# Top-100 attention: two thresholds picked by a product with a one-hot table and a sum, in place of an accumulating operation each

## The chip, the cores and the metric

One core of a Trainium2 chip runs the whole program in one launch. The metric is the device time of an execution in microseconds (us). A core has five engines that run their own instruction streams side by side and wait for each other through semaphores: TensorE (PE: matmuls, with PEld for the loading of weights), VectorE (DVE), ScalarE (ACT), GpSimd (POOL) and SyncE (SP, which only issues transfers here).

## The reference, cut to what matters

The model is a two-layer audio tower: a tokenizer, an attention with a top-k mask, a mixture of experts, a second (linear) attention and a second mixture. The change lies in the first attention:

```python
B, N, C = x.shape                      # 16, 250, 192; 12 heads of 16
attn = jnp.einsum('bhnd,bhmd->bhnm', q, k) * SCALE
kth = jax.lax.top_k(attn, 100)[0][..., -1:]        # the 100th largest score of each row
attn = jnp.where(attn >= kth, attn, -jnp.inf)
attn = jax.nn.softmax(attn, axis=-1)
out = jnp.einsum('bhnm,bhmd->bhnd', attn, v)
```

All values are float32.

## The kernel before

The work of the first attention is cut into 48 units (16 batches of 3 groups of heads). A unit has four heads, each with 250 rows of scores in two halves of 125 partitions: eight tiles of 125 x 250, handled as four pairs, s = 0 to 3.

The 100th largest score of a row isn't found by sorting. A threshold near it is refined by three counts on ScalarE (L940) with small steps on VectorE (`a_steps`). Then VectorE counts how many scores lie at or above the threshold (`numbers`, L1271), and `ranks` (L1277, L1278) turns the count into `rank`: the place that the wanted score takes among the largest ones below the threshold, 0 to 15. `squares`, `farthest` and `outside` test whether a rank lies outside this window of 16; a flag then sends the unit to an exact fallback (`a_full`), whose code is jumped over while the flag is 0.

`a_top` does the rest for one pair of tiles, two halves at a time: a mask takes away the scores at or above the threshold (L1341), MAX8 finds the eight largest of what is left (L1346), MATCH_REPLACE8 removes them (L1350), and a second MAX8 finds the next eight (L1354). Now `m16` holds the 16 candidates in order. The pick (L1359), once for each half, compares a table 0 to 15 (`iota`) with the tile's rank, multiplies by `m16` and accumulates: the sum is the one candidate at the wanted place, and goes to `kth`. L1368 keeps the exponentials (`e_sb`, from ScalarE) of the scores at or above `kth`. TensorE transposes them (L596) and multiplies them with the values (L610).

The units run as a software pipeline in periods (`a_period`). In one period VectorE runs `a_top` four times for the unit that is five periods old, and puts small pieces of work for other units into its gaps, as a list of five callables `beside`: behind the mask, the first MAX8, the replacement, the second MAX8 and the pick. The pieces are the steps of the thresholds (at s = 0), the start of a new unit (s = 1), the counts and the ranks (s = 2) and the flag's test (s = 3: `squares` behind the mask, `farthest` behind the first MAX8, `outside` behind the replacement, nothing behind the second MAX8 and the pick).

Order on VectorE is that of the program. Results that a later instruction of the same engine reads are guarded by a chain of counted semaphores: `mark` counts an instruction, `wait()` holds the engine until all marked ones are done, `wait(but=1)` until all but the last are. `top`, `short` and `full` are three such chains.

Of the kernel before, what the change touches and what calls it, by code (L numbers as in the profile page):

```python
# [15 lines left out]
ALU = mybir.AluOpType  # L16
ACT = mybir.ActivationFunctionType
AX = mybir.AxisListType

B = 16  # L20
P = 125
# [10 lines left out]
TOPK = 100  # L32
# [27 lines left out]
UT = 2 * UH  # L60
# [33 lines left out]
def ge(eng, sem, value):  # L94

    if isinstance(value, int) and value <= 0:
        return
    eng.wait_ge(sem, value)
# [52 lines left out]
def build(nc, d, out):  # L151
    with ExitStack() as ctx:
        def sb(name, shape):
            return ctx.enter_context(nc.sbuf_tensor(name, shape, F32))

        def sem(name):
# [7 lines left out]
        w = {name: sb("w_" + name, list(ap.shape)) for name, ap in d.items()  # L164
             if name not in ("frames", "btok", "d_1", "d_2", "b_bd", "c_qk", "b_g", "b_u")}
# [8 lines left out]
        late = sb("late", [128, 2 * 128 * T1 + T1 * C])  # L174
# [5 lines left out]
        def own(shape, area=arena):  # L180

            n = int(np.prod(shape[1:]))
            at[0] += n
            assert at[0] <= area.shape[1], (at[0], area.shape)
            v = area[0:shape[0], at[0] - n:at[0]]
            names = "abcde"[:len(shape) - 1]
            if len(names) == 1:
                return v
            sizes = {k: x for k, x in zip(names, shape[1:])}
            return v.rearrange(f"p ({' '.join(names)}) -> p {' '.join(names)}", **sizes)  # L190
# [46 lines left out]
        above = own([P, UT], late)  # L237
        way = own([P, UT], late)
        off = own([P, 3, UT], late)
        picked = own([P, 2, 16], late)  # L240
        rank = own([P, 2, UT], late)
        m16 = own([P, 2, 16], late)
        m8 = own([P, 8], late)
        kth = own([P, 2, 2], late)
# [851 lines left out]
        def _(dv):  # L1096
# [8 lines left out]
            def carry(at=4):  # L1105

                dv.memset(carrier[0:1, at:at + 1], 0.0)
# [57 lines left out]
            top, short, full = Chain(dv, top_step), Chain(dv, short_step), Chain(dv, full_step)  # L1165
# [93 lines left out]
            def a_rank(u):  # L1259


                n, ub = u[3:]
                m = n_par(u)
                mid = (WINDOW - 1) / 2.0

                def numbers(two):
                    if two == 0:
                        dv.wait_ge(step_set, n + 3)
                        carry(6)
                    for t in (2 * two, 2 * two + 1):  # L1270
                        short.mark(dv.tensor_scalar(mk[:, m, t, :], s_sb[:, ub, t, 0:N],  # L1271
                                                    thr[:, (m + 4) % 2, 3, t:t + 1], None, ALU.is_ge, ALU.add,
                                                    accum_out=above[:, t:t + 1]))

                def ranks():
                    short.wait()
                    short.mark(dv.tensor_scalar(off[:, 0, :], above, -1.0, TOPK - 1.0 - mid, ALU.mult, ALU.add))  # L1277
                    short.mark(dv.tensor_scalar(rank[:, m, :], above, -1.0, TOPK - 1.0, ALU.mult, ALU.add))  # L1278

                def squares():  # L1280
                    short.wait()
                    short.mark(dv.tensor_tensor(off[:, 1, :], off[:, 0, :], off[:, 0, :], ALU.mult))

                def farthest():
                    short.wait()
                    short.mark(dv.tensor_reduce(off[:, 2, 0:1], off[:, 1, :], AX.X, ALU.max))

                def outside():
                    short.wait()
                    dv.tensor_scalar(bad[:], off[:, 2, 0:1], (WINDOW / 2) ** 2, None,  # L1290
                                     ALU.is_ge).then_inc(bad_set, 1)

                return [lambda two=two: numbers(two) for two in range(4)], (ranks, squares, farthest, outside)

            def a_flag(u):
# [5 lines left out]
            def a_full(u):  # L1301

                n, ub = u[3:]
                m = n_par(u)
                dv.wait_ge(bad_read, n + 1)
                carry()
                dv.reg_load(flag, badi[0:1, 0:1])
                with dv.If_ne(flag, 0):  # L1310
                    with dv.Fori(0, UT) as t:
                        full.start()
                        full.link(dv.tensor_copy(work[:, 0, :], s_sb[:, ub, bass.ds(t, 1), 0:N]))
                        with dv.Fori(0, ROUNDS - 1):
                            full.start()
                            full.link(dv.max(m8[:], work[:, 0, :]))
                            full.link(dv.match_replace(work[:, 0, :], m8[:], work[:, 0, :], -BIG))
                        full.start()
                        full.link(dv.max(m8[:], work[:, 0, :]))

                        at = (TOPK - 1) % 8
                        full.link(dv.tensor_scalar(mk[:, m, bass.ds(t, 1), :].rearrange("p o n -> p (o n)"),
                                                   s_sb[:, ub, bass.ds(t, 1), 0:N].rearrange("p o n -> p (o n)"),
                                                   m8[:, at:at + 1], None, ALU.is_gt))
                    full.start()
                    full.link(dv.memset(rank[:, m, :], 0.0))

            def nothing():

# [2 lines left out]
            def a_top(u, s, beside):  # L1332

                after_mask, after_max, after_replace, after_max2, after_pick = beside
                if not u:
                    for piece in beside:
                        piece()
                    return
                n, ub = u[3:]
                m = n_par(u)  # L1340
                top.mark(dv.scalar_tensor_tensor(work, mk[:, m, 2 * s:2 * s + 2, :], -BIG,  # L1341
                                                 s_sb[:, ub, 2 * s:2 * s + 2, 0:N], ALU.mult, ALU.add))
                after_mask()
                top.wait()
                for half in (0, 1):
                    top.mark(dv.max(m16[:, half, 0:8], work[:, half, :]))  # L1346
                after_max()
                for half in (0, 1):
                    top.wait(but=1)
                    top.mark(dv.match_replace(work[:, half, :], m16[:, half, 0:8], work[:, half, :], -BIG))  # L1350
                after_replace()
                for half in (0, 1):
                    top.wait(but=1)
                    top.mark(dv.max(m16[:, half, 8:16], work[:, half, :]))  # L1354
                after_max2()
                for half in (0, 1):
                    t = 2 * s + half
                    top.wait(but=1)
                    top.mark(dv.scalar_tensor_tensor(picked[:, half, :],  # L1359
                                                     w["iota"][:], rank[:, m, t:t + 1], m16[:, half, :],  # L1360
                                                     ALU.is_equal, ALU.mult, accum_out=kth[:, s % 2, half:half + 1]))
                after_pick()
                dv.wait_ge(e_set, UH * n + s + 1)
                ge(dv, pt_ps, UH * n + s - 1)
                for half in (0, 1):
                    t = 2 * s + half
                    top.wait(but=1 - half)
                    ins = dv.scalar_tensor_tensor(p_sb[:, s % 2, half, :], s_sb[:, ub, t, 0:N],  # L1368
                                                  kth[:, s % 2, half:half + 1], e_sb[:, s, half, :],
                                                  ALU.is_ge, ALU.mult)  # L1370
                ins.then_inc(p_set, 1)
# [309 lines left out]
```

## Time and profile before

| | |
|---|---|
| Time, median of 3 runs (range) | 2747.17 us (2743.49 to 2749.01) |
| Time of the profiled execution | 2747.71 us |
| Its span, from the first to the last instruction | 2745.9 us |
| TensorE matmuls busy | 2251.8 us (82%) |
| VectorE busy | 1849.6 us (67%) |
| ScalarE busy | 1338.4 us (49%) |
| GpSimd busy | 258.6 us (9%) |

The profile is of one execution. The shares are means over stages with different limits, so the stage with the changed lines is to be read by itself. In a timeline each row is an instruction, or several alike behind each other, with its start, its duration and its line of the program; a duration in brackets is the time for which the engine sat idle before it, and what ended that. Instructions of VectorE are pipelined, so that one can start before the one ahead has ended.

### The profile page before, as it was taken

Reading aid. Unit: us, or ns where it says so; the run is one execution under the profiler, and the core shown is the slowest. Engines: PE = TensorE matmul, PEld = TensorE weight load, DVE = VectorE, ACT = ScalarE, POOL = GpSimd, SP = SyncE. Lnnn points to the kernel's source line nnn. Section 1 sums busy time; section 2 is a strip of 40 time slices with the busy share of each in tenths; the row PEclk is TensorE's granted clock in tenths of the full one; section 3 lists DMA queues with packets and bytes.
Section 4 is the critical chain, followed back from the end, with each engine's and each line's share of the span. In section 5 each row is a group of like instructions: output and inputs, shape, how many; then the busy total and the mean of one; then the engine's idle time right before and its main releaser. Section 6 shows DMA issues by size and latency. Waiting matters only on the chain. (4 is left out here: it accounts for less than half of the span.)

```text
span 2745.9 us, 41131 instructions
## 1 busy us (share of the span) xinstructions
PE 2251.8 (82%) x11650; PEld 1888.2 (69%) x11650; DVE 1849.6 (67%) x7260; ACT 1338.4 (49%) x3978; POOL 258.6 (9%) x449
## 2 busy tenths in 40 slices
PE   7567767776677677775589999998999799999999
PEld 3456666665566566664467777777888688888888
DVE  3389999999999999999656666663444233333333
ACT  2588778777877787886223323321111122222222
POOL 0100000000000000000012122110000011111110
PEclk9866767666776676665599999999999799999999
DMA  4000000000000000000200000000000000000000
GB/s 110 0 1 1 1 1 1 1 0 1 1 1 1 1 1 1 1 1 1 70 1 0 0 0 0 0 2 1 0 0 1 1 4 7 6 6 6 6 6 10
DMA packets 8919, 17.27 MB, mean 6 GB/s; under 512 B 1910, under 2 KB 7772, under 8 KB 8284
## 3 DMA queue, kind: packets, MB, share of 16 engines
q1 hardware_dynamic: 5920, 12.28, 1.7%
q10 hardware_dynamic: 2848, 3.46, 0.4%
q14 instruction: 115, 0.94, 0.1%
q8 instruction: 36, 0.59, 0.1%
HBM read 12.27 MB, written 3.07 MB: 6 GB/s over the span
## 5 line engine op out<-in xcount | busy, mean ns | idle before, releaser
L940 ACT ACTIVATE late<-arena,late 125x250 bf16<-125x250 f32 x1152 | 562.8, 500 | 57.3 <-DVE late L1255 57.3
L1490 DVE TENSOR_TENSOR pair<-pair,arena 128x500 f32<-128x500 f32 x192 | 172.8, 906 | 356.0 <-PE bank L731 298.9
L596 PE MATMUL bank<-w_ident,late 125*125 125x125 f32 x768 | 194.5, 397 | 225.4 <-DVE late L1368 225.2
L610 PEld LDWEIGHTS bank<-vaug,late 125*125 125x125 f32 x1536 | 266.0, 253 | 129.7 <-ACT late L950 117.1
L610 PE MATMUL bank<-vaug,late 125*125 125x17 f32 x1536 | 257.4, 305 | 89.1 <-ACT late L950 89.1
L596 PEld LDWEIGHTS bank<-w_ident,late 125*125 125x125 f32 x768 | 153.4, 279 | 238.3 <-DVE late L1368 237.8
L576 PE MATMUL bank<-late 128*125 128x251 f32 x768 | 289.6, 518 | 22.9 <-POOL late L438 20.8
L731 PE MATMUL bank<-late,pair 128*125 128x192 f32 x1536 | 274.9, 332 | 0.2 <-DVE pair L1490 0.2
L731 PEld LDWEIGHTS bank<-late,pair 128*125 128x125 f32 x1536 | 246.6, 187 | 30.8 <-issue 21.2
L1035 ACT ACTIVATE pair<-bank 128x500 f32<-128x500 f32 x192 | 104.0, 585 | 294.2 <-PE bank L709 273.7
L940 ACT ACTIVATION_READ_ACCUMULATOR late<-arena,late 125x1 f32 x1152 | 228.1, 198 | 0.0
L576 PEld LDWEIGHTS bank<-late 128*125 128x125 f32 x768 | 184.1, 264 | 51.4 <-POOL late L438 23.5
L1030 ACT ACTIVATE arena<-bank,w_b_bg 128x250 f32<-128x250 f32 x192 | 81.9, 467 | 236.0 <-PE bank L709 222.4
L1468 DVE SCALAR_TENSOR_TENSOR arena<-arena 128x250 f32<-128x250 f32 x192 | 88.9, 463 | 149.9 <-ACT arena L1030 127.9
L923 ACT COPY arena<-bank 125x502 f32<-125x502 f32 x192 | 110.2, 576 | 158.0 <-PE bank L576 157.5
L701 PE MATMUL bank<-xT,late 128*128 128x250 f32 x768 | 182.0, 381 | 0.0
L958 ACT ACTIVATE late<-arena,late 125x250 f32<-125x250 f32 x384 | 173.3, 505 | 0.7 <-issue 0.4
L1368 DVE SCALAR_TENSOR_TENSOR late<-arena,late 125x250 f32<-125x250 f32 x384 | 167.4, 477 | 2.5 <-DVE late L1359 1.9
L1271 DVE TENSOR_SCALAR_CACHE_REDUCE pair<-arena,late 125x250 bf16<-125x250 f32 x384 | 164.0, 465 | 0.0
L731 PE MATMUL bank<-w_b_d,pair 128*125 128x192 f32 x768 | 153.0, 339 | 9.8 <-DVE pair L1478 9.8
L701 PEld LDWEIGHTS bank<-xT,late 128*128 128x128 f32 x768 | 143.2, 193 | 13.0
L1350 DVE MATCH_REPLACE8 late<-late 125x250 f32<-125x250 f32 x384 | 151.8, 403 | 0.0
(171 smaller groups left out, 4478.7 us busy)
## 6 DMA issues: line engine op xcount, KB each, us to landing
out_h<-osb ACTq DMA_DIRECT2D x16, 187.5 KB
late<-in_d SPq DMA_DIRECT2D x1, 2304.0 KB, 13.8
arena<-in_frames SPq DMA_DIRECT2D x1, 1562.5 KB
late<-in_d SPq DMA_DIRECT2D x1, 1536.0 KB, 7.3
w_b_d<-in_b_d SPq DMA_DIRECT2D x1, 1152.0 KB
w_a_qk<-in_a_qk SPq DMA_DIRECT2D x1, 768.0 KB
w_b_g<-in_b_g SPq DMA_DIRECT2D x1, 768.0 KB
w_b_u<-in_b_u SPq DMA_DIRECT2D x1, 768.0 KB
```

The lines of the kernel that those rows point to most:

```text
L576: ins = pe.matmul(bank[2 + s % 2][0:P, half * (N + 1):(half + 1) * (N + 1)], qz[:, qk_slot(u), s, half * P:half * P + P], qk[:, qk_slot(u) ...
L596: ins = pe.transpose(bank[4][0:P, kh * N + half * P:kh * N + half * P + P], p_sb[:, s % 2, half, kh * P:kh * P + P], ident[0:P, 0:P])
L610: ins = pe.matmul(bank[5][0:P, at:at + VW], pT[:, s % 2, kh, half * P:half * P + P], vaug[:, p, kh, UH * g + s, :], start=kh == 0, stop=kh ...
L701: pe.matmul(bank[UP[slot % 4]][:, i * N:(i + 1) * N], whole[i][:, at:at + 128], xT[:, p, 0, :], start=i == 0, stop=False, skip_group_check ...
L731: ins = pe.matmul(D[0:P, half * C:(half + 1) * C], hid[:, s % 2, i, half * P:half * P + P], wd, start=(m == 1 and s == 0 and i == 0 and ha ...
L923: sc.copy(s_sb[:, ub, 2 * s:2 * s + 2, :].rearrange("p t n -> p (t n)"), bank[2 + s % 2][0:P, 0:2 * (N + 1)]).then_inc(s_set, 1)
L940: ins = sc.activation(junk[:, t, :], s_sb[:, ub, t, 0:N], ACT.Sign, bias=thr[:, (n_par(u) + k + 1) % 2, k, t:t + 1], scale=-1.0, accum_out ...
L958: ins = sc.activation(e_sb[:, s, half, :], s_sb[:, ub, t, 0:N], ACT.Exp, bias=nmx[:, ub, t:t + 1], scale=float(DH) ** -0.5)
L1271: short.mark(dv.tensor_scalar(mk[:, m, t, :], s_sb[:, ub, t, 0:N], thr[:, (m + 4) % 2, 3, t:t + 1], None, ALU.is_ge, ALU.add, accum_out=ab ...
L1350: top.mark(dv.match_replace(work[:, half, :], m16[:, half, 0:8], work[:, half, :], -BIG))
L1368: ins = dv.scalar_tensor_tensor(p_sb[:, s % 2, half, :], s_sb[:, ub, t, 0:N], kth[:, s % 2, half:half + 1], e_sb[:, s, half, :], ALU.is_ge ...
L1490: dv.tensor_tensor(hid[:, s % 2, :, :], gl[:, s % 2, :, :], c, ALU.mult).then_inc(hid_set[1], 1)
```

## The change

`rank` is kept for one unit, not two, since it is used up at once: behind `squares`, one comparison of `iota`, repeated for eight tiles, with the eight ranks, each repeated 16 times, writes the table `hot` for the unit (eight rows of 16, with a 1 at the wanted place). In `a_top` the two accumulating operations become one product of `m16` with the two rows of `hot` and one sum over the last axis that writes both thresholds. The product waits for both of the second MAX8, the sum for the product, and the first half of L1368 for the sum; before, the first of each two waited for all results but the last. The fallback sets `hot` with two memsets where it set `rank` with one.

```diff
-        rank = own([P, 2, UT], late)
+        rank = own([P, UT, 1], late)
+        hot = own([P, 2, UT, 16], late)
...
-                    short.mark(dv.tensor_scalar(rank[:, m, :], above, -1.0, TOPK - 1.0, ALU.mult, ALU.add))
+                    short.mark(dv.tensor_scalar(rank[:, :, 0], above, -1.0, TOPK - 1.0, ALU.mult, ALU.add))

                 def squares():
                     short.wait()
                     short.mark(dv.tensor_tensor(off[:, 1, :], off[:, 0, :], off[:, 0, :], ALU.mult))
+                    short.mark(dv.tensor_tensor(hot[:, m], w["iota"][:].rearrange("p (o k) -> p o k", o=1).to_broadcast([P, UT, 16]),
+                                                rank[:].to_broadcast([P, UT, 16]), ALU.is_equal))
...
                     full.start()
-                    full.link(dv.memset(rank[:, m, :], 0.0))
+                    full.link(dv.memset(hot[:, m], 0.0))
+                    full.link(dv.memset(hot[:, m, :, 0:1], 1.0))
...
                 after_max2()
-                for half in (0, 1):
-                    t = 2 * s + half
-                    top.wait(but=1)
-                    top.mark(dv.scalar_tensor_tensor(picked[:, half, :],
-                                                     w["iota"][:], rank[:, m, t:t + 1], m16[:, half, :],
-                                                     ALU.is_equal, ALU.mult, accum_out=kth[:, s % 2, half:half + 1]))
+                top.wait()
+                top.mark(dv.tensor_tensor(picked, m16[:], hot[:, m, 2 * s:2 * s + 2, :], ALU.mult))
+                top.wait()
+                top.mark(dv.tensor_reduce(kth[:, s % 2, :], picked, AX.X, ALU.add))
                 after_pick()
                 dv.wait_ge(e_set, UH * n + s + 1)
                 ge(dv, pt_ps, UH * n + s - 1)
                 for half in (0, 1):
                     t = 2 * s + half
-                    top.wait(but=1 - half)
+                    if half == 0:
+                        top.wait()
                     ins = dv.scalar_tensor_tensor(p_sb[:, s % 2, half, :], s_sb[:, ub, t, 0:N],
```

## Rows read from the trace of the kernel before

**Rows 1.** Page, part 2: VectorE's busy tenths in 40 slices of the span.
```profile
DVE  3389999999999999999656666663444233333333
```

**Rows 2.** Busy time by engine (and instructions), granted clock, from 200 to 1200 us.
```profile
200.00:1200.00 1000.00, 718.80 (x3251) 627.46 (x3250) 948.95 (x4430) 790.35 (x2693) 66.68 (x195) 0.70 0.00 1
```

**Rows 3.** Waits, 200 to 1200 us: who <- whom, total us, times, longest us.
```profile
PE bank L596 <- DVE late L1368: 183.2, 81, 6.4
DVE carrier L1107 <- issue: 43.1, 46, 3.3
DVE late L1368 <- DVE late L1359: 1.9, 6, 0.3
```

**Rows 4.** Timelines of ScalarE and VectorE in a late period: ScalarE's last count, VectorE's memset.
```profile
1291.56 0.49 ACT L940 ACTIVATE late<-arena,late 125x250 bf16<-125x250 f32 x1
...
1307.51 0.06 DVE L1107 MEMSET carrier<- 1x1 f32 x1 [0.62 <-issue]
```

**Rows 5.** Timeline of VectorE, start of s = 3: mask, square, the MAX8 pair.
```profile
701.65 0.67 DVE L1341 SCALAR_TENSOR_TENSOR late<-pair,arena 125x500 f32<-125x500 bf16 x1
702.24 0.16 DVE L1282 TENSOR_TENSOR late<-late 125x8 f32<-125x8 f32 x1
702.36 0.74 DVE L1346 MAX8 late<-late 125x8 f32<-125x250 f32 x2
```

**Rows 6.** Timeline of VectorE, first unit: ranks, square, farthest, each waiting for the last.
```profile
144.35 0.17 DVE L1278 TENSOR_SCALAR late<-late 125x8 f32<-125x8 f32 x1
144.55 0.17 DVE L1282 TENSOR_TENSOR late<-late 125x8 f32<-125x8 f32 x1
144.75 0.16 DVE L1286 TENSOR_REDUCE late<-late 125x1 f32<-125x8 f32 x1
```

**Rows 7.** VectorE by line and shape, 0 to 1350: busy us, mean ns, idle before.
```profile
L1178 DVE TENSOR_REDUCE late<-arena 125x8 f32<-125x2000 f32 x48 | 107.1, 2231 | 15.0 <-issue 15.0
...
L1139 DVE TENSOR_TENSOR hb<-h,bank 125x384 f32<-125x384 f32 x15 | 8.2, 550 | 0.7
```

**Rows 8.** The pick's line alone: least, median and longest duration in ns.
```profile
L1359 DVE SCALAR_TENSOR_TENSOR late<-w_iota,late x384: 213/229/452, 158.0 to 1343.1; 125x16 f32<-125x16 f32 x192
```

**Rows 9.** Timeline of VectorE, end of s = 3: MAX8 pair, two picks, L1368.
```profile
703.91 0.73 DVE L1354 MAX8 late<-late 125x8 f32<-125x250 f32 x2
704.56 0.22 DVE L1359 SCALAR_TENSOR_TENSOR late<-w_iota,late 125x16 f32<-125x16 f32 x1
...
704.71 0.23 DVE L1359 SCALAR_TENSOR_TENSOR late<-w_iota,late 125x16 f32<-125x16 f32 x1
704.86 0.09 DVE L1359 DVE_READ_ACCUMULATOR late<-w_iota,late 125x1 f32 x1
704.92 0.87 DVE L1368 SCALAR_TENSOR_TENSOR late<-arena,late 125x250 f32<-125x250 f32 x2
```

**Rows 10.** The same stretch of s = 0.
```profile
712.29 0.73 DVE L1354 MAX8 late<-late 125x8 f32<-125x250 f32 x2
...
713.02 0.23 DVE L1359 SCALAR_TENSOR_TENSOR late<-w_iota,late 125x16 f32<-125x16 f32 x1
...
713.42 0.86 DVE L1368 SCALAR_TENSOR_TENSOR late<-arena,late 125x250 f32<-125x250 f32 x2
```

**Rows 11.** The same stretch of s = 1.
```profile
718.62 0.74 DVE L1354 MAX8 late<-late 125x8 f32<-125x250 f32 x2
...
719.33 0.23 DVE L1359 SCALAR_TENSOR_TENSOR late<-w_iota,late 125x16 f32<-125x16 f32 x1
...
719.72 0.87 DVE L1368 SCALAR_TENSOR_TENSOR late<-arena,late 125x250 f32<-125x250 f32 x2
```

**Rows 12.** The same stretch of s = 2, from the first pick on.
```profile
700.42 0.23 DVE L1359 SCALAR_TENSOR_TENSOR late<-w_iota,late 125x16 f32<-125x16 f32 x1
...
700.88 0.86 DVE L1368 SCALAR_TENSOR_TENSOR late<-arena,late 125x250 f32<-125x250 f32 x2
```

**Rows 13.** Timeline of VectorE, end of a batch's statistics: idle time in brackets.
```profile
707.88 0.17 DVE L1117 COPY mv<-mvb 125x4 f32 x1 [0.15 <-DVE mvb L1115]
```

## The prediction, made before the changed kernel ran

> **What bounds the kernel now.** I read the 40 slices of the page first. The first attention layer is the stretch in which VectorE's digits stand at 9 [rows 1], from about 140 to 1350 us, 44% of the span. The stage table then asks how full VectorE is in there: 949 us of the 1000 between 200 and 1200, against 719 for TensorE's matmuls and 790 for ScalarE [rows 2]. The changed lines lie in this stage alone. The list of waits says who follows whom: TensorE's transposes (L596) wait 183 us of that stretch for VectorE's L1368, the masked exponentials that come right behind the pick, while VectorE itself waits 43 us in 46 pieces at a small memset and 1.9 us in 6 pieces ahead of L1368, and for nothing else of note [rows 3].
>
> Are those 43 us slack in which VectorE waits for others? The memset stands right behind the read of the flag and its branch, at the top of a period, and ahead of a wait for ScalarE's counts. In a late period the memset is still 0.62 us late, although ScalarE's last count had begun 16 us before it [rows 4]. So I read most of this idle time as the cost of the branch itself: it stays whatever else happens. VectorE sets the pace, and what one of the 48 units gains or loses on it shows 48 times in the end.
>
> **How VectorE chains instructions.** Two readings carry the sum. Without a wait, an instruction starts about 0.08 us before the one ahead of it ends: the 0.67 us mask starts at 701.65 and the square behind it at 702.24 [rows 5]. With a wait for the instruction just ahead it starts after the end: 144.35 + 0.17 = 144.52 and the next at 144.55; 144.55 + 0.17 = 144.72 and the next at 144.75 [rows 6]; the mask ends at 702.32 and MAX8, which waits for it, starts at 702.36 [rows 5]. I take a gap of 0.035 us. A full wait on the neighbour thus costs about 0.115 us over no wait, if nothing stands between.
>
> **The change, part by part.** There are 48 units of four tile pairs (s = 0 to 3).
>
> **Durations.** No product of 32 elements, sum of 32 or comparison of 128 stands in this trace. The 8-element product takes 0.16 us [rows 5], the 384-element L1139 550 ns [rows 7], so 1.04 ns an element: 0.185 us for 32 and 0.285 us for 128. The sum takes 0.16 us over 8 [rows 6] and 2231 ns over 2000 [rows 7], the same slope: 0.185 us for 32.
>
> **The pick.** Before, each half was one accumulating instruction (median 229 ns, x384) [rows 8] with an accumulator read behind it, and each waited only for the result before the last one, so that the first started while the second MAX8 still ran. After, the product waits for the second MAX8, the sum for the product, and L1368 for the sum. At s = 3, with nothing beside it, the MAX8 pair ends at 703.91 + 0.73 = 704.64; the product would start at 704.675, the sum 0.22 later (0.185 + 0.035), L1368 another 0.22 later, at 705.115. It started at 704.92 [rows 9]. Loss 0.195. At s = 0 MAX8 ends at 713.02, product 713.055, L1368 713.495 against 713.42 [rows 10]. Loss 0.075: the small instruction that stood between the pick and L1368 now runs in the shadow of the sum. At s = 1, by the same steps, MAX8 ends at 719.36, L1368 at 719.835 against 719.72 [rows 11]. Loss 0.115. At s = 2 four counts stand between MAX8 and the pick and two instructions (ranks) behind it, so both outer waits are covered. Product 700.42, sum 700.64, ranks until 700.64 + 0.105 + 0.08 + 0.08 = 700.905 against 700.88 [rows 12]. Loss 0.025.
>
> Sum 0.41 us a unit, 19.7 us. The cover is the neighbours' work: without it each of the 192 pairs would lose the 0.195 of s = 3, 37 us in all.
>
> **The one-hot table** is made once a unit, at s = 3, between the mask and MAX8. MAX8 waits there for the mask anyway, which covers only 702.32 to 702.36. The comparison starts at 702.32, and MAX8 follows 0.08 before its end, at 702.525 instead of 702.36 [rows 5]: loss 0.165, 7.9 us in all. Its operands are repeated reads; at half the time per element the loss is 4.8 us, at twice 14. The next instruction that waits for the table, the farthest distance, stands behind two MAX8 and waits no longer.
>
> **Edits at nothing:** the rank written once instead of twice (same instruction L1278), the two memsets of the fallback (not executed while the flag is 0; the branch that skips them is there already), and the second half of L1368, whose wait only goes. No DMA and no other queue is touched. Behind L1368 wait TensorE's transposes and ScalarE's copies; both come later by the same amount and already wait for VectorE.
>
> Sum: 27.6 us. The profiled execution took 2747.7 us, a span of 2745.9 and 1.8 around it, and is 0.5 above the median of 2747.2. 2747.7 + 27.6 = 2775.3. The six waits of 0.31 us ahead of L1368 [rows 3] may swallow a part, at most 1.9; I predict 2774.5 us.
>
> What could shift this: a first pick instruction of s = 2 sometimes takes up to 452 ns in place of 229 [rows 8]; if the product or the sum are held up likewise once more per unit, that is 0.22 us x 48 = 11 us more, 2785. If the product and the sum took only the 0.16 us that 8 elements take, each pair would lose 0.05 less, 0.2 a unit, 10 us: 2765.
>
> **The rivals.**
>
> **Waits cost nothing (faster).** Place: the two waits inside the pick and the one ahead of it. If the next instruction can start 0.08 before the end all the same, a pair takes 2 x 0.105 = 0.21 instead of the 0.30 that two picks take (704.56 to 704.71 is 0.15) [rows 9]: -0.09 x 192 = -17.3, with the table +7.9: 2738 us. It turns from loss to gain where the waits expose under 0.05 us a pair (4 x 0.09 - 0.165 = 0.195 a unit); I have 0.19 a pair. For it: half of the neighbours do cover waits, as at s = 2. Against it: every waited pair in rows 5 and 6. Chance 6%.
>
> **Each instruction holds the engine for its whole duration, waited or not (faster still).** Then only instruction time counts: gone are 8 x (0.23 + 0.09) = 2.56 us a unit [rows 8, 9], new are 4 x 0.37 + 0.285 = 1.765, so -0.8 x 48 = -38: 2709 us. Against it: the overlap of 0.08 in rows 5 and 9, and the 0.15 between two picks that take 0.23. Chance 3%. This is what a page of the Trainium skill speaks for: VectorE: DVE Perf Modes says under "The DRAIN you can't avoid" that a semaphore after each operation costs nothing extra, and under "Rules for kernel authors" to minimise the number of operations, not of semaphores. By that rule this change (16 instructions a unit out, 9 in) should win. The trace disagrees for small instructions: 0.08 us apart without a wait, 0.20 with one [rows 5, 6]. The same section adds that an operation which is not held starts earlier, and that is what the rows show.
>
> **Absorbed (same).** If the 43 us ahead of the memset were a wait for ScalarE's counts [rows 3], about 0.9 us a period, the 0.58 us a unit would come out of it: 2747. Against it is the late period above [rows 4]. Chance 4%.
>
> **Dearer waits.** One waited instruction, L1117 behind its statistics, started 0.15 us after the end of what it waited for, not 0.035 [rows 13]. With that gap each of s = 0, 1 and 3 loses 3 x 0.115 more and s = 2 about 0.19: 1.2 x 48 = 59 more, 2834. Against it: the small product and sum in rows 6 are the same kinds of instruction as the new ones, and their gap is 0.03. Chance 5%.
>
> **How the numbers follow.** The forecast, a loss of 0.4 to 0.8 us a unit, has 82%. Its own bounds are 2765 and 2785; the table's two ends (3 us less, 6 more) widen them to a range of 2762 to 2791, which leaves the rivals and a little of the forecast out. About 0.2%, 5.5 us, is what a measurement of this kernel can tell from no change. Faster: 6 + 3 = 9%. Same: 4% and 1% for a forecast cut short, 5%. Slower: 86%.
>
> **What would show it.** In the changed profile the sum should start 0.21 to 0.23 us after the product, at s = 3 L1368 0.21 to 0.23 after the sum and about 0.47 after the end of MAX8; the comparison should take 0.28 us and push MAX8 at s = 3 from 0.71 to 0.87 us after the mask's start. VectorE's idle time ahead of the product, the sum and L1368 should be new and sum to some 15 us. The stage should be some 27 us longer and all that lies behind it as long as before. The prediction is wrong if the idle time at the top of a period shrinks instead, if the product starts before MAX8 ends, or if another engine's wait takes the loss.

## The result, and the profile after

| | before | after |
|---|---|---|
| Median of 4 runs (range) | 2747.38 us (2743.49 to 2749.01) | 2787.40 us (2784.72 to 2788.14) |
| Profiled execution, its span | 2747.71, 2745.9 | 2787.33, 2782.8 |

The ratio is 1.0145, with a 95% interval of 1.0129 to 1.0161: 40 us slower. The prediction was 2774.5 us, 27 slower, with a range up to 2791. Of the executions below, one of the kernel before (2782 us) and one with a copy added (3683 us) ran at a lower granted clock, 0.81 and 0.55 where the others had 0.83 to 0.85, and are left out.

The loss lies in the stage that was named. The last unit's attention results are divided on VectorE at 1384.38 us of the span after, and were at 1348.01 before: 36.4 of the 36.9 us. From there to the end both take 1398. The other 3 of the 40 us lie outside the span: around it are 4.5 us in the profiled execution after, 1.8 before, and the trace doesn't show why. The forecast's 27.6 is to be held against 36.9. The stage table after [for rows 2] and the list of waits [for rows 3], both from 200 to 1200 us (columns as there):

```profile
200.00:1200.00 1000.00, 698.23 (x3161) 606.18 (x3162) 936.70 (x4040) 770.02 (x2618) 63.85 (x190) 0.70 0.00 1
```
```profile
PE bank L597 <- DVE late L1371: 219.9, 88, 6.1
...
DVE carrier L1108 <- issue: 40.8, 45, 1.1
...
DVE late L1371 <- DVE late L1363: 3.1, 6, 0.5
```

VectorE is busy for 937 us of the 1000 where it had 949, and runs 4040 instructions there instead of 4430. TensorE waits longer for the masked exponentials (L1371 now, L1368 before): 220 us, not 183. The idle time at the top of a period is what it was (40.8 us in 45 pieces, 43.1 in 46 before): it absorbed nothing, as one expects of a branch's cost and not of a wait for ScalarE. So VectorE still sets the pace, does less, and stands still more. Where, the groups by line and the timeline say. The first fence has the three new instructions, with busy us, mean ns and the idle time before them, and L1371; the second is VectorE's fourth pair (s = 3) of an ordinary period, start, duration, line, to be held against rows 5 and 9. The idle time ahead of the three is 1.8 + 6.5 + 13.2 = 21.5 us, where some 15 was forecast.

```profile
L1371 DVE SCALAR_TENSOR_TENSOR late<-arena,late 125x250 f32<-125x250 f32 x378 | 164.4, 476 | 13.2 <-DVE late L1363 3.1
...
L1361 DVE TENSOR_TENSOR late<-late 125x32 f32<-125x32 f32 x189 | 37.3, 197 | 1.8
L1363 DVE TENSOR_REDUCE late<-late 125x2 f32<-125x32 f32 x189 | 35.2, 186 | 6.5
...
L1284 DVE TENSOR_TENSOR late<-w_iota,late 125x128 f32<-125x128 f32 x48 | 13.7, 286 | 0.0
```
```profile
745.78 0.67 DVE L1345 SCALAR_TENSOR_TENSOR late<-pair,arena 125x500 f32<-125x500 bf16 x1
746.37 0.16 DVE L1283 TENSOR_TENSOR late<-late 125x8 f32<-125x8 f32 x1
746.45 0.29 DVE L1284 TENSOR_TENSOR late<-w_iota,late 125x128 f32<-125x128 f32 x1
746.65 0.73 DVE L1350 MAX8 late<-late 125x8 f32<-125x250 f32 x2
...
748.20 0.73 DVE L1358 MAX8 late<-late 125x8 f32<-125x250 f32 x2
748.96 0.19 DVE L1361 TENSOR_TENSOR late<-late 125x32 f32<-125x32 f32 x1
749.19 0.19 DVE L1363 TENSOR_REDUCE late<-late 125x2 f32<-125x32 f32 x1
749.51 0.87 DVE L1371 SCALAR_TENSOR_TENSOR late<-arena,late 125x250 f32<-125x250 f32 x2
```

Three of the four steps are as forecast. MAX8 follows the mask after 0.87 us, not 0.71. The product starts 0.76 us after the MAX8 pair, 0.03 behind its end. The sum starts 0.23 us after the product. But L1371 starts 0.32 us after the sum, where 0.22 was forecast: the sum ends at 749.38, and 0.13 us pass, not 0.035. Over all 192 pairs of both timelines, the mean time from a pair's mask to its L1368 (L1371) changed like this, in us:

| pair | forecast | measured | of it up to the product | from the product (first pick) on |
|---|---|---|---|---|
| s = 0 | +0.075 | +0.161 | +0.038 | +0.123 |
| s = 1 | +0.115 | +0.217 | +0.057 | +0.160 |
| s = 2 | +0.025 | -0.043 | +0.002 | -0.045 |
| s = 3, with the table | +0.360 | +0.457 | +0.273 | +0.184 |
| a unit | +0.575 | +0.792 | | |
| 48 units | 27.6 | 38.0 | | |

### The profile page after: what moved, and what is told of

Same layout as the page of the kernel before. It is cut to its first block and busy times, and to the rows that moved or that the text cites. A ratio compares the mean times of both kernels' runs of the same rounds, so it can differ in the third digit from the quotient of the medians.

```text
span 2782.8 us, 40795 instructions
## 1 busy us (share of the span) xinstructions
PE 2255.9 (81%) x11650; PEld 1888.1 (68%) x11650; DVE 1869.8 (67%) x6924; ACT 1340.5 (48%) x3978; POOL 257.2 (9%) x449
## 5 line engine op out<-in xcount | busy, mean ns | idle before, releaser
L1371 DVE SCALAR_TENSOR_TENSOR late<-arena,late 125x250 f32<-125x250 f32 x384 | 167.0, 476 | 13.6 <-DVE late L1363 3.1
```

## The experiments

In all of them the kernel before ran on the same chip, with medians from 2747.3 to 2748.7 us; a ratio is to that.

**The waits for the other engines, first.** Behind the sum VectorE meets two waits for other engines: `e_set` (ScalarE's exponentials are there) and `pt_ps` (TensorE has transposed an earlier pair). Do they cost the 0.1 us?

```diff
                 after_max2()
+                dv.wait_ge(e_set, UH * n + s + 1)
+                ge(dv, pt_ps, UH * n + s - 1)
                 top.wait()
                 top.mark(dv.tensor_tensor(picked, m16[:], hot[:, m, 2 * s:2 * s + 2, :], ALU.mult))
                 top.wait()
                 top.mark(dv.tensor_reduce(kth[:, s % 2, :], picked, AX.X, ALU.add))
                 after_pick()
-                dv.wait_ge(e_set, UH * n + s + 1)
-                ge(dv, pt_ps, UH * n + s - 1)
```

> The changed kernel, with VectorE's two waits for the other engines (for ScalarE's exponentials and for TensorE's transposes) moved from behind the sum to ahead of the product. In the changed kernel L1371 starts 0.32 us after the sum's start, where 0.22 was forecast. Theory A, these two waits stand behind the sum in VectorE's stream and cost the 0.1 us there: the distance falls to 0.22 to 0.25, 192 pairs x 0.08 = 15 us, 2772 us. Theory B, the sum's result comes late, and theory C, L1371 is late in taking a scalar that was just written: the distance stays at 0.32, 2787 us.

Measured: 2777.2 us, ratio 1.0113 (1.0099 to 1.0126), 10 us under the changed kernel (7.0 by the spans). VectorE's timeline of that run, s = 3:

```profile
716.86 0.73 DVE L1358 MAX8 late<-late 125x8 f32<-125x250 f32 x2
717.73 0.19 DVE L1363 TENSOR_TENSOR late<-late 125x32 f32<-125x32 f32 x1
717.95 0.18 DVE L1365 TENSOR_REDUCE late<-late 125x2 f32<-125x32 f32 x1
718.18 0.87 DVE L1371 SCALAR_TENSOR_TENSOR late<-arena,late 125x250 f32<-125x250 f32 x2
```

L1371 now follows the sum by 0.23 us, as theory A says; B and C fall. But the product starts 0.87 us after MAX8, not 0.76: the 0.1 us went with the two waits. Only at s = 2, where the product's own wait had been met long before, nothing came back (0.246 + 0.322 us from product to L1371 became 0.247 + 0.247). So the two waits cost something where the instruction's own wait blocks, and nothing where it doesn't.

**A copy between sum and L1371.** This separates what is late.

```diff
+                top.wait()
+                top.mark(dv.tensor_copy(kcopy[:, s % 2, :], kth[:, s % 2, :]))
...
-                                                  kth[:, s % 2, half:half + 1], e_sb[:, s, half, :],
+                                                  kcopy[:, s % 2, half:half + 1], e_sb[:, s, half, :],
```

> The changed kernel, with a small copy of the two thresholds between the sum and L1371, which reads the copy. It waits for the sum and L1371 waits for it; the two waits for the other engines stand ahead of the copy. Theory A (those two waits) and theory B (the sum's result comes late): the copy starts 0.32 us after the sum, and L1371 starts 0.04 us after the copy's end. Theory C (L1371 is late behind whatever writes its scalar): the copy starts 0.22 us after the sum, and L1371 0.13 us after the copy's end. In all of them a pair is some 0.17 to 0.2 us longer, 192 x 0.19 = 36 us, about 2823 us.

Measured: 2816.6 us (2823 expected), ratio 1.0225 (1.0128 to 1.0323). VectorE, s = 1:

```profile
724.43 0.18 DVE L1364 TENSOR_REDUCE late<-late 125x2 f32<-125x32 f32 x1
724.53 0.16 DVE L1199 SCALAR_TENSOR_TENSOR late<-late 125x8 f32<-125x8 f32 x1
724.75 0.17 DVE L1369 COPY late<-late 125x2 f32<-125x2 f32 x1
724.95 0.87 DVE L1374 SCALAR_TENSOR_TENSOR late<-arena,late 125x250 f32<-125x250 f32 x2
```

The copy, which now stands behind the two waits, is 0.32 us behind the sum; the instruction that reads the copied scalars starts 0.03 us after the copy's end. A just-written scalar isn't what makes L1371 late. With the run before it, only A is left.

**The waits at the mask.** The instruction stream says what is special about them. For s = 3 in the changed kernel the program has, on VectorE (register arithmetic left out):

```
TensorReduce     waits for: top_step >= 35
EventSemaphore   waits for: top_step >= 36, pt_ps
TensorScalarPtr  waits for: e_set                 (L1371)
```

L1371 carries only the wait for ScalarE. The wait that really blocks, `top_step >= 36` for the sum, is in a wait instruction of its own ahead of it. The Trainium skill (Perfetto Trace Analysis, Identifying Dependency Chains) says that such EventSemaphore instructions may be put in ahead of an instruction that waits for several engines; the stream above agrees.

What one costs is measured here. The trace has the wait instructions too, though the timelines leave them out: in the fourth pair shown for the changed kernel one starts at 749.41, 0.04 us behind the sum's end, takes 0.05 us, and L1371 starts 0.095 us after its start. Register arithmetic for the two waits' numbers is no rival: it runs at 749.20, beside the sum, and the last eleven units, whose code has none there, show 0.32 us too. The next kernel gives both waits to the mask of the same pair, which has no wait of its own on this chain:

```diff
+                dv.wait_ge(e_set, UH * n + s + 1)
+                ge(dv, pt_ps, UH * n + s - 1)
                 top.mark(dv.scalar_tensor_tensor(work, mk[:, m, 2 * s:2 * s + 2, :], -BIG,
...
                 after_pick()
-                dv.wait_ge(e_set, UH * n + s + 1)
-                ge(dv, pt_ps, UH * n + s - 1)
```

> The changed kernel, with the two waits for the other engines moved up to the mask (L1345 of the changed kernel) of the same pair, which has no wait of its own on VectorE's chain. With the waits moved to the product, L1371 followed the sum by 0.22 us, but the product came 0.07 to 0.10 us later behind MAX8, except at s = 2, where its own wait had long been met. Theory A, made narrower: an instruction with several waits gets a separate wait instruction ahead of it, and a wait that really blocks costs 0.09 us more there than on the instruction itself; where nothing blocks it costs nothing. Then sum to L1371 is 0.22, MAX8 to product 0.77, and the mask starts no later: 0.08 + 0.105 + 0.075 + 0.145 = 0.405 us a unit, 19 us under the changed kernel, 2768 us. Rival, two more waits cost 0.09 us wherever they stand: the mask starts 0.09 us later behind L1371 and the time stays near 2777 to 2787.

Measured: 2763.7 us, ratio 1.0051 (1.0037 to 1.0066), 24 us under the changed kernel (21.6 by the spans). VectorE, s = 1:

```profile
729.37 0.74 DVE L1360 MAX8 late<-late 125x8 f32<-125x250 f32 x2
730.02 0.15 DVE L1194 SCALAR_TENSOR_TENSOR late<-late 125x8 f32<-125x8 f32 x1
730.14 0.19 DVE L1363 TENSOR_TENSOR late<-late 125x32 f32<-125x32 f32 x1
730.37 0.19 DVE L1365 TENSOR_REDUCE late<-late 125x2 f32<-125x32 f32 x1
730.48 0.16 DVE L1198 SCALAR_TENSOR_TENSOR late<-late 125x8 f32<-125x8 f32 x1
730.60 0.87 DVE L1371 SCALAR_TENSOR_TENSOR late<-arena,late 125x250 f32<-125x250 f32 x2
731.38 0.67 DVE L1347 SCALAR_TENSOR_TENSOR late<-pair,arena 125x500 f32<-125x500 bf16 x1
```

The product is 0.77 us behind MAX8, the sum and L1371 follow at 0.23 each, and the next mask, which now has the two waits, is 0.78 us behind L1371, as it was (0.79). The waits cost nothing there; only a period's first mask is 0.04 us later behind the last L1371 (mean 2.99 us, 2.95 in the changed kernel). The six longer stops ahead of L1371 in the list of waits (3.1 us in 1000) are not in it either. The rival falls.

**The same in the kernel before.** Only the two waits moved to the mask, as above.

> The kernel before, with the two waits for the other engines moved up to the mask in the same way; picks and all else as they were. Theory A: before, the extra cost shows only at s = 3, where nothing stands behind the pick, 0.06 us between the accumulator read and L1368, and in the six gaps of 0.31: 48 x 0.06 + 1.9 = 4.8 us less, 2742.5 us. Against it the fifth run then shows what the change costs without this term: 2768 - 2742.5, 25 us, which is close to the forecast's 27.6. Rival (waits cost wherever they stand): 2747 or a little above.

Measured: 2745.0 us, ratio 0.9986 (0.9977 to 0.9995). VectorE, s = 3, against rows 9:

```profile
702.95 0.73 DVE L1356 MAX8 late<-late 125x8 f32<-125x250 f32 x2
703.59 0.22 DVE L1361 SCALAR_TENSOR_TENSOR late<-w_iota,late 125x16 f32<-125x16 f32 x1
...
703.89 0.09 DVE L1361 DVE_READ_ACCUMULATOR late<-w_iota,late 125x1 f32 x1
703.89 0.87 DVE L1368 SCALAR_TENSOR_TENSOR late<-arena,late 125x250 f32<-125x250 f32 x2
```

L1368 starts with the second accumulator read, no longer 0.06 us behind it. This is the fastest of all kernels run, and its gain is 0.05 to 0.23%. Without the cost of the extra wait instruction on either side, the change loses 2763.7 - 2745.0 = 18.7 us (by the spans 2761.2 - 2741.7 = 19.5).

**The change's waits on the old picks.** Is that remainder waiting, or the price of product, sum and table? On top of the kernel just shown:

```diff
                 for half in (0, 1):
                     t = 2 * s + half
-                    top.wait(but=1)
+                    top.wait(but=half)
                     top.mark(dv.scalar_tensor_tensor(picked[:, half, :],
...
-                    top.wait(but=1 - half)
+                    if half == 0:
+                        top.wait()
```

> The kernel before with the waits for the other engines at the mask (the sixth run, 2745 us), and with the change's two outer waits put on the old picks: the first pick waits for both of the second MAX8 and the first half of L1368 for both picks. No table, no product, no sum. If the change loses by waits that are exposed, and not by what product and sum take, this must lose about as much: the first pick 0.12, 0.06 and 0.04 us later at s = 3, 1 and 0, L1368 0.12, 0.03 and 0.03 later behind it, and nothing at s = 2: 0.40 x 48 = 19 us, 2764 us, where the fifth run (product, sum and table with the same waits) took 2763.7. Rival, the waits are cheap and the product, the sum and the table are dear: 2747 to 2750 us.

Measured: 2756.7 us, ratio 1.0033 (1.0021 to 1.0046). VectorE, s = 3:

```profile
708.59 0.73 DVE L1356 MAX8 late<-late 125x8 f32<-125x250 f32 x2
709.35 0.23 DVE L1361 SCALAR_TENSOR_TENSOR late<-w_iota,late 125x16 f32<-125x16 f32 x1
709.51 0.08 DVE L1361 DVE_READ_ACCUMULATOR late<-w_iota,late 125x1 f32 x1
709.51 0.23 DVE L1361 SCALAR_TENSOR_TENSOR late<-w_iota,late 125x16 f32<-125x16 f32 x1
709.67 0.08 DVE L1361 DVE_READ_ACCUMULATOR late<-w_iota,late 125x1 f32 x1
709.79 0.87 DVE L1369 SCALAR_TENSOR_TENSOR late<-arena,late 125x250 f32<-125x250 f32 x2
```

No operation was added, two waits only were made stricter, and 11.7 us were lost (14.5 by the spans). At s = 3 the first pick is 0.12 us later and L1368 (L1369 in this kernel) 0.14 later behind it, at s = 0 and 1 it is 0.07 and 0.11 in all (expected: 0.12 and 0.12, 0.07 and 0.09). The time is 7 us under what was expected, for the most part because the pair s = 2 became 0.11 us shorter, not unchanged (below): 5 us in 48 units. So waiting is the larger part of the 19 us.

What product and sum cost by themselves shows between this run and the fifth, which have the same waits. From mask to L1371 the fifth run's pairs are 0.02 us longer at s = 0 and 1, 0.01 shorter at s = 2, and 0.17 longer at s = 3, where the table's 0.16 stands. So a product and a sum take hardly more than two picks that wait as they do: the change loses by the waits and by the table. (The medians differ by 7.0 us, and where the loop's code ends VectorE stops for 3.3 us here, 0.65 in the fifth run.)

**The table alone, and the table moved.** First the kernel before with the table made and not used:

```diff
+        hot = own([P, 2, UT, 16], late)
...
                     short.mark(dv.tensor_tensor(off[:, 1, :], off[:, 0, :], off[:, 0, :], ALU.mult))
+                    short.mark(dv.tensor_tensor(hot[:, m], w["iota"][:].rearrange("p (o k) -> p o k", o=1).to_broadcast([P, UT, 16]),
+                                                rank[:, m, :].rearrange("p (u o) -> p u o", o=1).to_broadcast([P, UT, 16]),
+                                                ALU.is_equal))
```

> The kernel before, with the one-hot table made as in the change and not used; the picks stay as they were. If the table is the term of 0.163 us a unit that the changed trace shows, 48 x 0.163 = 7.8 us over the kernel before, 2755 us, and the pick's part of the change is the other 32 us. If the table costs more than its own place shows (through code that is fetched or through other engines), it is 2760 us or above.

Measured: 2754.3 us, ratio 1.0024 (1.0014 to 1.0034), so 5.6 us. MAX8 at s = 3 is 0.163 us later, 7.8 us in all, as forecast; the stops of 0.31 us ahead of L1368 didn't occur in this run (first pick to L1368 at s = 3: mean 0.35 us, 0.41 before), which gives 2.8 back.

Then the changed kernel with the table behind the sum of s = 3 (the first half of L1378 waits for the sum alone, the second half for the table too):

```diff
...
-                a_top(old, 3, (squares, farthest, outside, nothing, nothing))
+                a_top(old, 3, (squares, farthest, outside, nothing, table))
```

> The changed kernel, with the comparison that makes the one-hot table moved from between mask and MAX8 of the fourth pair to behind its sum, where VectorE waits for the sum anyway. The forecast's term for the table: MAX8 of the fourth pair starts 0.70 us after the mask again, not 0.87, and the comparison (0.205 us until the next instruction can start, 0.105 behind the sum) fits into the 0.32 us between sum and L1371: 48 x 0.163 = 7.8 us less, 2779.5 us. Rival, the table costs VectorE's time wherever it stands: 2787 us, with L1371 of the fourth pair 0.15 us or more later.

Measured: 2780.8 us, ratio 1.0107 (1.0081 to 1.0134), 6.6 us under the changed kernel (8.1 by the spans). VectorE, s = 3:

```profile
742.03 0.67 DVE L1349 SCALAR_TENSOR_TENSOR late<-pair,arena 125x500 f32<-125x500 bf16 x1
742.62 0.15 DVE L1283 TENSOR_TENSOR late<-late 125x8 f32<-125x8 f32 x1
742.74 0.74 DVE L1354 MAX8 late<-late 125x8 f32<-125x250 f32 x2
...
745.28 0.19 DVE L1367 TENSOR_REDUCE late<-late 125x2 f32<-125x32 f32 x1
745.38 0.28 DVE L1286 TENSOR_TENSOR late<-w_iota,late 125x128 f32<-125x128 f32 x1
745.60 0.87 DVE L1378 SCALAR_TENSOR_TENSOR late<-arena,late 125x250 f32<-125x250 f32 x2
```

The mask reaches MAX8 in 0.71 us again, and L1378 is 0.32 us behind the sum although 0.28 us of work stand between: what an exposed wait costs can be had back by work that fits.

**Interleaved.** If waits are the loss, cover them: the next pair's mask ahead of the product, the small piece between product and sum, the next pair's first MAX8 between sum and L1371.

```diff
+                    if s + 1 < UH:
+                        mask(s + 1)
...
+                    upto(found)
                     top.mark(dv.tensor_tensor(picked, m16[:, s % 2], hot[:, m, 2 * s:2 * s + 2, :], ALU.mult))
+                    k = top.k
+                    beside[s][4]()
+                    upto(k)
                     top.mark(dv.tensor_reduce(kth[:, s % 2, :], picked, AX.X, ALU.add))
+                    k = top.k
+                    if s + 1 < UH:
+                        beside[s + 1][0]()
+                        first_max(s + 1)
...
+                    upto(k)
```

> The changed pick in an order that covers its waits: the mask of the next pair stands between the second MAX8 and the product, the neighbour's small piece between product and sum, the next pair's first MAX8 between sum and L1371, and the table between product and sum of the fourth pair; the mask's result and the 16 candidates get a second buffer; the waits for the other engines stand on instructions whose own wait is met. If the loss is exposed waits and nothing else, product and sum cost 0.21 us a pair against 0.30 for two picks: -0.09 x 4, -0.1 for gaps of before that are covered too, +0.09 for the table and +0.12 for the last pair's sum, so -0.25 us x 48 = -12 us against the kernel before, 2735 us. If product and sum cost more than their issue, or if the later L1371 makes TensorE or ScalarE late, 2747 us or above.

Measured: 2771.3 us, ratio 1.0083 (1.0068 to 1.0097): 36 us over what was expected. In most periods VectorE takes as long as before (24.5, 23.8, 24.8 and 24.0 us, where before had 24.3, 23.9, 24.6 and 24.2), so the expected gain isn't there: the fourth pair's product, sum and L1371 still wait in the open (1.28 us from the second MAX8 to L1371, 1.01 in rows 9). And every third period is 1.4 us longer (28.3 and 29.4 us for 26.8 and 28.0). The list of waits, VectorE, 200 to 1200 us, has two entries that neither the kernel before nor the changed one has there, the lower two of these:

```profile
DVE carrier L1108 <- issue: 29.1, 32, 1.1
DVE badi L1304 <- PE bank L587: 12.1, 13, 1.0
DVE carrier L1108 <- ACT late L941: 11.6, 13, 1.0
```

The first of the two is new idle time: VectorE waits for the flag's product on TensorE, for 0.99 us in most of the long periods. The second isn't: with the line ahead of both, the memset's idle time is 40.7 us in 45 pieces, and the changed kernel has 40.8 in 45; a part of it is put down to ScalarE now. So the flag makes up about 1 of the 1.4 us. To see whether the flag's wait comes from the later L1371 of the third pair, this was issued ahead of the fourth pair's first MAX8.

> The interleaved order, with L1371 of the third pair issued ahead of the fourth pair's first MAX8, not behind it, 0.65 us earlier. In the interleaved run VectorE's periods are as long as before the change, but every third one is 1.4 us longer: there VectorE waits about 1 us for TensorE's flag product and about 1 us for ScalarE's counts. If that comes from the later L1371, through TensorE's transposes, these waits shrink by 0.65 us or more each in 16 periods, 10 to 20 us, 2752 to 2761 us. Rival, they have another cause: 2771 us.

Measured: 2761.9 us, ratio 1.0050 (1.0033 to 1.0067), 9.4 us less and just outside the upper end expected. The same waits, and the one between them:

```profile
DVE carrier L1108 <- issue: 29.7, 33, 1.1
DVE carrier L1108 <- ACT late L941: 6.8, 7, 1.0
DVE side L1229 <- issue: 5.5, 6, 1.0
DVE badi L1304 <- PE bank L587: 4.6, 13, 0.4
```

The flag's wait shrank from 0.99 to 0.35 us a time, by the 0.65 us that L1371 came earlier, and by 7.5 us in these 1000. The wait at the top of a period did not shrink, against what was expected: in six of its 13 periods VectorE now stops as long one instruction later, at L1229. TensorE's stream is in order: the transposes of a pair stand ahead of the flag's product, so a later L1371 makes the flag late. What makes up the other 0.4 us of the long periods stays open. No version with product and sum came under the kernel before.

## Why the prediction was right or wrong

**Right: what bounds the kernel, and the direction.** VectorE's stream sets the stage's length; a loss of 0.79 us a unit showed as 36.9 us of span. The idle time at the top of a period absorbed nothing.

**Right: two small dependent instructions cost more than two accumulating ones that overlap.** Product 0.19 us and sum 0.186 where nothing beside them interferes (forecast 0.185), 0.03 to 0.04 us from the end of one to the start of the next (0.035), the product behind MAX8 at 0.77 (0.77), the table 0.163 (0.165). The change's waits alone on the old picks lose 11.7 us, two thirds of the 18.7 that the change loses without the wait instruction; the table is about the rest.

**Wrong in size: the sum's distance to L1371,** the second 0.22 of the forecast's step at s = 3, and likewise at s = 0 and 1. It is 0.30 to 0.33, and 0.70 in the six stops (below). The step took the gap of an instruction that carries its own blocking wait [rows 6] for one whose blocking wait stands in a separate instruction. With the waits at the mask it is 0.22, and the changed kernel 24 us faster. Three pairs at about 0.1 us, less 0.07 at s = 2, make up the 0.22 us a unit, 10 us, by which the measured pairs exceed the forecast. The kernel before showed the larger gap. Its timeline has, among rows 9, the first pick's accumulator read:

```profile
704.71 0.08 DVE L1359 DVE_READ_ACCUMULATOR late<-w_iota,late 125x1 f32 x1
```

It ends at 704.79, and L1368, whose first half waits for it, starts 0.13 us later, at 704.92, with a wait instruction between them at 704.83. That distance was not read.

That 2787 us lies inside the range is luck: its upper part stood for a held-up product or sum and for a dearer table, and neither made the difference. No term of the sum stood for the wait instruction.

**Wrong in sign: s = 2.** Forecast +0.025, measured -0.043. The picks there are often held up (the first up to 427 ns; the 452 of rows 8 is a second one); the means from first pick to L1368 were 0.614 us before, 0.569 after, and 0.530 with the old picks and stricter waits. GpSimd's copies for the next unit run in that stretch, and the traces point to them: before, 25 of the 48 first picks at s = 2 took over 250 ns, and a copy (L438) ran beside each of them; at s = 0, 1 and 3 no copy ran beside a first pick, and none took over 235 ns. After, 10 products took over 250 ns, all beside a copy. A copy does not always hold a pick up (17 before took less beside one), and no run moved the copies.

**The rivals.** That waits cost nothing, and that every instruction holds the engine for its whole time, both fall. The Trainium skill's sentence that a semaphore after each operation costs nothing extra (VectorE: DVE Perf Modes, The DRAIN you can't avoid) does not hold for these instructions: stricter waits alone cost 11.7 us in 192 pairs. "Dearer waits" had the right idea with the wrong place: it applied its 0.15 us to three waits a pair where one was dear. The instruction that it was read off, L1117 [rows 13], shows the same thing: its blocking wait stands in a register instruction at 707.76, 0.04 us behind the end of what it waits for, and the copy starts 0.12 us after that.

**The six stops** ahead of L1368 were not swallowed: they grew from 0.31 to 0.5 us. They are gone where the waits for the other engines stand elsewhere, but also in the kernel before with the table added. They come once in each of the loop's six turns, always in the same one of the six periods that its code holds; what causes them stays open. Of the difference between the table's 38.0 and the span's 36.9 us, one stop explains most: where the loop's code ends, VectorE waited 3.27 us once before, and 0.65 after.

## What to carry to other kernels

On an engine that sets the pace, count the blocking waits of a chain, not its instructions: replacing overlapping operations by fewer dependent ones lost here, and with other work between them most periods came out level, not shorter. Let an instruction carry its blocking wait itself, and put waits that have long been met on an earlier instruction that blocks on nothing; look in the instruction stream for separate wait instructions. The price of the new wait can often be read from the old trace at the same instruction: end of the last writer to start of the reader.

## What the runs showed of the hardware that was not expected

A blocking wait in a separate wait instruction cost 0.09 to 0.1 us more than the same wait on the instruction itself (0.32 against 0.22 us from sum to L1371, 0.87 against 0.77 from MAX8 to the product), and nothing if it had already been met. An accumulating operation over 16 elements and its accumulator read let the next instruction start 0.15 us after it, though they take 0.23 and 0.08 us; a dependent product and sum over 32 elements take 0.45 us from start to the reader's start. A pick beside a GpSimd copy took up to 0.45 us, one without never over 0.24 (kernel before, 384 picks).
